# Gated experts: group numbers multiplied in by ScalarE and VectorE per group, and the final combination on VectorE alone

## The diff under test

In the list stage GpSimd no longer multiplies the group numbers in. A group's number is now a constant of the program, and each group has an instruction of its own: 6 of the 8 groups of a batch by ScalarE, behind its copy with the partition numbers, and 2 by VectorE, behind `lane_hot`. In the combination VectorE alone adds both experts' rows to the residual, 64 instructions for 32 tiles; the scratch copy `first` and the adds of GpSimd and VectorE over whole chunks are gone. The rest of the diff adjusts the counts of `consts` (11 to 10).

```diff
@@ list stage @@
-            group_no = sbo("group_no", [P, GROUPS], BF16)
+            group_no = lambda g: float(1 + g % TILES + g // TILES * 2 * TILES)
+            BY_ACT = 6
...
-                    g.iota(group_no[:], [[2 * TILES, 2], [1, TILES]], base=1, channel_multiplier=0, **loose).then_inc(consts, 1)
...
-                    for n in range(GROUPS // BATCH):
-                        pool.wait_ge(hot, 2 * n + 1)
-                        if n >= 2:
-                            pool.wait_ge(hot_used, (n - 1) * BATCH)
-                        g.tensor_tensor(numbered[n % 2][:, :, 0], block_hot[n % 2][:],
-                                        group_no[:, n * BATCH:n * BATCH + BATCH].unsqueeze(2).to_broadcast([P, BATCH, SLOTS]),
-                                        ALU.mult).then_inc(by_group, 1)
@@ TensorE @@
-                            pe.wait_ge(by_group, n + 1)
+                            pe.wait_ge(by_group, n * BY_ACT + BY_ACT)
+                            pe.wait_ge(rest_by_group, (n + 1) * (BATCH - BY_ACT))
@@ ScalarE @@
                         nc.scalar.activation(numbered[n % 2][:, :, 1], block_hot[n % 2][:], ACT.Copy,
                                              scale=part_no[:, 0:1]).then_inc(by_part, 1)
+                        for j in range(BY_ACT):
+                            nc.scalar.activation(numbered[n % 2][:, j, 0], block_hot[n % 2][:, j], ACT.Copy,
+                                                 scale=group_no(n * BATCH + j)).then_inc(by_group, 1)
@@ VectorE @@
+                        dve.wait_ge(hot, 2 * n + 1)
+                        for j in range(BY_ACT, BATCH):
+                            v.tensor_scalar(numbered[n % 2][:, j, 0], block_hot[n % 2][:, j],
+                                            group_no(n * BATCH + j), None, ALU.mult).then_inc(rest_by_group, 1)
@@ combination, GpSimd @@
-                for c in range(CHUNKS - 1):
-                    some = slice(c * EACH, c * EACH + EACH)
-                    pool.wait_ge(weighted, c * EACH + EACH)
-                    pool.wait_ge(added, c * EACH + EACH)
-                    g.tensor_tensor(tiles[:, some], tiles[:, some], first[:, some], ALU.add).then_inc(summed, 1)
@@ combination, ScalarE @@
-                for c in range(CHUNKS):
-                    act.wait_ge(y_loaded[c], 32)
-                    for tile in range(c * EACH, c * EACH + EACH):
-                        s.activation(first[:, tile], y_in[0][:, tile], ACT.Copy,
-                                     scale=r.weight[:, tile, 0:1]).then_inc(weighted, 1)
@@ combination, VectorE @@
                 for c in range(CHUNKS):
                     dve.wait_ge(y_loaded[c], 32)
-                    for tile in range(c * EACH, c * EACH + EACH):
-                        v.scalar_tensor_tensor(tiles[:, tile], y_in[1][:, tile], r.weight[:, tile, 1:2],
-                                               tiles[:, tile], ALU.mult, ALU.add).then_inc(added, 1)
-                some = slice(TILES - EACH, TILES)
-                dve.wait_ge(weighted, TILES)
-                dve.wait_ge(added, TILES)
-                v.tensor_tensor(tiles[:, some], tiles[:, some], first[:, some], ALU.add).then_inc(summed, 1)
+                    for q in range(2):
+                        for tile in range(c * EACH, c * EACH + EACH):
+                            if q:
+                                dve.wait_ge(added, c * EACH + tile + 1)
+                            v.scalar_tensor_tensor(tiles[:, tile], y_in[q][:, tile], r.weight[:, tile, q:q + 1],
+                                                   tiles[:, tile], ALU.mult, ALU.add).then_inc(added, 1)
```

More of the change, by code:

```diff
@@ L1212, in swiglu_experts @@
             spread, ranked, totalled, step = sem("spread"), sem("ranked"), sem("totalled"), sem("step")
+            rest_by_group = sem("rest_by_group")
             hot, by_group, by_part, hot_used = sem("hot"), sem("by_group"), sem("by_part"), sem("hot_used")
@@ L1232, in _ @@
                     g.iota(first_slot[:], [[P, SLOTS]], base=0, channel_multiplier=0, **loose).then_inc(consts, 1)
-                    g.iota(group_no[:], [[2 * TILES, 2], [1, TILES]], base=1, channel_multiplier=0, **loose).then_inc(consts, 1)
                     g.iota(part_no[:], [[1, 1]], base=0, channel_multiplier=1, **loose).then_inc(consts, 1)
-                    pool.wait_ge(consts, 9)
+                    pool.wait_ge(consts, 8)
                     g.affine_select(before[:], before[:], [[1, P]], ALU.is_ge, 0.0, base=-1,
@@ L1253, in _ @@
                     r.tensor(pe)
-                    pe.wait_ge(consts, 11)
+                    pe.wait_ge(consts, 10)
                     pe.wait_ge(masked, 2)
@@ L1278, in _ @@
                     r.scalar(act)
-                    act.wait_ge(consts, 11)
+                    act.wait_ge(consts, 10)
                     for n in range(GROUPS // BATCH):
@@ L1299, in _ @@
                     r.vector(dve)
-                    dve.wait_ge(consts, 11)
+                    dve.wait_ge(consts, 10)
                     ids8 = k.expert_ids[:].unsqueeze(1).to_broadcast([P, TILES, E])
@@ L1374, in swiglu_experts @@
         gathered, scattered = ([sem(f"{n}{i}") for i in range(4)] for n in ("gathered", "scattered"))
-        first = k.y[:].rearrange("p (t c) -> p t c", c=C)
         y_loaded = [sem(f"y_loaded{i}") for i in range(CHUNKS)]
-        weighted, summed = sem("weighted"), sem("summed")
         x_turned, hi_taken, lo_taken = sem("x_turned"), sem("hi_taken"), sem("lo_taken")
```

## The program it belongs to

```python
flat = x.reshape(-1, C)                       # 4096 tokens, C = 128
probs = softmax(flat @ router_w.T)            # 8 experts
topk_probs, topk_idx = top_k(probs, 2)
topk_probs = topk_probs / (sum(topk_probs) + 1e-09)
h1 = einsum('nc,ehc->neh', flat, w1)          # H = 341, padded to 342
h3 = einsum('nc,ehc->neh', flat, w3)
y = einsum('neh,ech->nec', silu(h1) * h3, w2)
out = einsum('ne,nec->nc', gates, y)          # gates: topk_probs at topk_idx
t = t + out
```

## Where the time went without the edit

| | before |
|---|---|
| time, median of 3 runs | 1151.14 us (1150.63 to 1153.52) |
| the profiled execution's own time | 1154.03 us |
| its span | 1152.3 us |
| mean granted TensorE clock | 0.892 |
| PE busy | 908.1 us (79%) |
| DVE busy | 751.9 us (65%) |
| ACT busy | 607.0 us (53%) |
| POOL busy | 295.6 us (26%) |

### Profiler output for the unedited kernel

One profiled execution on the slowest core, in us unless ns is written; L12 is line 12 of the kernel. 1 busy time (PEld: TensorE's weight loads), 2 busy tenths in 40 slices (PEclk: granted clock), 3 DMA queues, 4 the chain that ended last, 5 costly groups with the idle time before them and its releaser, 6 DMA issues. The chain is left out here.

```text
span 1152.3 us, 20557 instructions
## 1 busy us (share of the span) xinstructions
PE 908.1 (79%) x6472; PEld 706.4 (61%) x6474; DVE 751.9 (65%) x1754; ACT 607.0 (53%) x1424; POOL 295.6 (26%) x277
## 2 busy tenths in 40 slices
PE   3499999956365379999970579898989677999998
PEld 3377877844254267888750356566666446777775
DVE  3456667696756934444436658686869746889987
ACT  0044344344414244444434557676767566888885
POOL 1497300043100557777754010102000000000000
PEclk8799999978586579999995679999999788999999
DMA  9704200000001011111123384544530015465440
GB/s 384 296 7 133 83 0 1 1 0 1 1 1 73 1 35 54 50 51 52 51 53 131 87 200 108 120 120 116 130 73 2 1 24 128 101 113 107 91 82 19
DMA packets 37410, 88.70 MB, mean 77 GB/s; under 512 B 6082, under 2 KB 7634, under 8 KB 35944
## 3 DMA queue, kind: packets, MB, share of 16 engines
q1 hardware_dynamic: 32744, 78.52, 25.1%
q0 software_dynamic: 4608, 9.45, 2.9%
HBM read 70.51 MB, written 17.43 MB: 76 GB/s over the span
## 5 line engine op out<-in xcount | busy, mean ns | idle before, releaser
L2189 ACT ACTIVATE f_prob<-psum,f_neg_max 128x128 f32<-128x128 f32 (+7 forms) x128 | 95.4, 746 | 41.8 <-DVE f_neg_max L2124 40.6
L2124 DVE TENSOR_REDUCE f_neg_max<-psum 128x1 f32<-128x128 f32 (+7 forms) x128 | 95.9, 751 | 27.4 <-PE psum L2033 26.3
L1742 ACT ACTIVATE e_hid<-psum,f_b 128x512 f32<-128x512 f32 x128 | 87.7, 690 | 32.3 <-PE psum L90 30.5
L1814 DVE TENSOR_TENSOR e_weighted_lo<-e_weighted,e_weighted_hi 128x512 fp32r<-128x512 f32 x128 | 88.5, 691 | 24.3 <-ACT e_weighted_hi L1748 18.4
L1015 PE MATMUL psum<-ident,y 128*128 128x128 f32 x128 | 34.1, 419 | 83.3 <-ACT y L975 82.7
L2047 PE MATMUL psum<-ident,f_prob 128*128 128x128 f32 x576 | 87.9, 280 | 11.5 <-DVE f_probT L2130 6.0
L1810 DVE TENSOR_TENSOR e_weighted<-e_hid,e_gate_all 128x512 f32<-128x512 f32 x128 | 87.6, 685 | 11.1 <-DMA e_gate_all<-gate_rows 11.1
L1542 DVE TENSOR_TENSOR e_hid<-e_gate,psum 128x342 f32<-128x342 f32 x72 | 36.8, 511 | 81.3 <-ACT e_gate L1496 77.1
L1748 ACT CAST e_weighted_hi<-e_weighted 128x512 fp32r<-128x512 f32 x128 | 78.3, 612 | 8.7 <-DVE e_weighted L1810 8.7
L1015 PEld LDWEIGHTS psum<-ident,y 128*128 128x128 f32 x128 | 22.5, 211 | 94.7 <-ACT y L975 93.8
L1403 POOL DMA_INDIRECT y_rows<-e_y_out,e_scatter_to x72 | 71.0, 987 | 30.0 <-issue 19.8
(11 more groups left out here) (413 smaller groups left out, 2393.2 us busy)
## 6 DMA issues: line engine op xcount, KB each, us to landing
e_gate_all<-gate_rows SPq DMA_DIRECT2D x16, 1024.0 KB, 11.6
conv_xs<-in_x_rows SPq DMA_DIRECT2D x8, 1152.0 KB, 20.1
qk_parts<-y SPq DMA_DIRECT2D x32, 256.0 KB, 3.7
f_q<-qk_parts SPq DMA_DIRECT2D x32, 256.0 KB, 5.3
f_k<-qk_parts SPq DMA_DIRECT2D x20, 256.0 KB, 7.6
conv_taps<-in_taps SPq DMA_DIRECT2D x8, 512.0 KB, 20.6
y<-qk_parts SPq DMA_DIRECT2D x12, 256.0 KB, 4.9
b_stage<-in_w SPq DMA_DIRECT2D x4, 684.0 KB, 4.2
```

The lines of the kernel that those rows point to most:

```text
L1742: s.activation(hid[n % HID][:], ps[:, n % 4], ACT.Gelu, bias=k.f1_b[:, n:n + 1]).then_inc(hid_taken, 1)
L1814: v.tensor_tensor(w_lo[n % RING], weighted[n % RING][:], w_hi[n % RING].bitcast(F32), ALU.subtract).then_inc(lo_ready, 1)
L2124: v.tensor_reduce(neg_max[:, n:n + 1], sc(n), AX.X, ALU.max, negate=True).then_inc(max_ready, 1)
L2189: s.activation(prob[n % 4][:, 0:(n // HEADS + 1) * P], sc(n), ACT.Exp, bias=neg_max[:, n:n + 1], accum_out=total[:, n:n + 1]).then_inc(pro ...
```

## A guess before measuring

GpSimd and VectorE together paced the list batches, and GpSimd's end closed the combination. Gains of 4.0 and 2.9 us gave 1151.1 - 4.0 - 2.9 = 1144.2 us; the stated forecast was 1144.3 us, range 1141.5 to 1148.0 us.

## Timing with the edit

Faster: a run takes 0.64% less time than it did.

| | before | changed |
|---|---|---|
| time, median | 1151.12 us (1150.63 to 1153.52) | 1144.59 us (1141.56 to 1145.99) |
| the profiled execution's span | 1152.3 us | 1144.2 us |
| ratio of the times | | 0.9936, interval 0.9911 to 0.9960 |

The changed kernel is 6.5 us faster. In a second comparison, side by side again, the ratio was 0.9919 (0.9892 to 0.9945), 9.3 us by the medians.

The account below looks back on a forecast made before the run.

Parts of the forecast that it names:

- this mechanism: List stage: VectorE's block_hot took 1.70 us beside GpSimd, 0.76 us before it worked; the change gives the 0.76 us back.
- The step that missed: List stage after the change: ScalarE sets the pace at 2.2 to 2.3 us a batch, 4.0 us less over eight.
- The short copies of ScalarE: List stage: six added ScalarE copies of 72 columns a batch, estimated at 0.25 us each, 1.5 us in all.
- The two short multiplies of VectorE: List stage: VectorE's two added multiplies a batch, put at about 0.3 us together.
- my 2.1 us: List stage: VectorE's need per batch, 0.67 + 1.14 us by its starts and about 0.3 us for two short multiplies.
- my sum: List stage gain: eight batches, each 0.5 us shorter at ScalarE's pace of 2.2 to 2.3 us, 4.0 us less.
- the block ends when GpSimd is done: Combination before the change: GpSimd ends the block at 616.4 + 10.65 = 627.05 us, long after ScalarE.
- 16.6 us from 607.27 us: Combination after the change: VectorE's sixty-four updates take 16.6 us, ending at about 624.1 us, 2.9 us less.

## Afterwards

### Why the prediction held, and where its steps missed

I forecast 1144.3 us, 6.9 us less; measured were 6.5 us in one comparison and 9.3 us in a second one, and by the two stretches of the traces 6.2 + 2.8 = 9.0 us. So the direction and the range held, and the size was too low by 2.1 us of the 9.0. That the first comparison came out within 0.3 us of 1144.3 is luck: its interval allows a gain from 4.6 to 10.2 us.

**The main cause is that GpSimd left both stretches.** With the list part alone changed, the list stretch fell from 27.2 to 21.0 us and the combination stayed at 20.0; with the combination alone changed, it fell to 17.2 us and the lists stayed at 27.2. In the list stage GpSimd's multiply was never only one of two copies that TensorE waited for: it kept VectorE standing. Put back beside the changed kernel, on data that nobody reads, the multiply made a batch 2.93 us instead of 1.98, and the list stretch 28.5 us instead of 21.0, longer than the 27.2 us before the change. The prediction read this mechanism rightly from block_hot, which took 0.76 us before GpSimd worked and 1.70 us beside it. GpSimd's own multiply took 2.06 us beside lane_hot and 1.15 us where VectorE had only a copy from PSUM and a reduction running when it started: where both instructions had two inputs in SBUF, the one that started second took longer. This agrees with the Trainium skill, "SBUF — State Buffer", section "Who interferes with whom": VectorE and GpSimd share a port pair that is held for a whole instruction, and a VectorE instruction with two inputs in SBUF contends for it, as do copies and multiplies by a number in the modes that use both ports.

**The step that missed: who sets the pace of the list stage afterwards.** I said ScalarE, at 2.2 to 2.3 us a batch against VectorE's 2.1, and 4.0 us of gain. It is VectorE, at 1.98 us (0.67 + 1.13 + 0.18 by its starts), and the gain is 6.2 us. Moving two groups from ScalarE to VectorE made a batch 2.16 us and the stretch 1.35 us longer, which it could not do if ScalarE set the pace. Two terms of the sum were mis-sized:
- The short copies of ScalarE. I took 0.25 us from one to the next; they come every (1.01 - 0.25) / 5 = 0.15 us, so ScalarE needs about 1.6 us a batch. I had scaled from copies of 128 columns every 0.29 us, whose scale is a column of weights; the new ones have a constant. The Trainium skill, "ScalarE: Activation LUTs", section "What ACT_TABLE_LOAD costs", has a constant's form at 186 ns + 0.833 ns a column and adds about 93 ns for each operand that is a column. For 72 columns an estimate by it is 246 ns, and the trace has 246 ns.
- The two short multiplies of VectorE. I took about 0.3 us a batch for them; by the starts they cost 0.18 us. With VectorE setting the pace at my 2.1 us the gain would have been 8 x 0.66 = 5.3 us, so this term was needed too.

The right pace in my sum gives 8 x 0.78 = 6.2 us, but not all eight batches gained. In the first one, before the change, GpSimd's multiply did not yet slow VectorE's block_hot and lane_hot, and the change costs it 0.2 us. The other seven gain (2.76 - 1.98) x 7 = 5.4 us. A further 0.9 us lies behind them: the comparison that VectorE makes after the last batch also stood beside GpSimd, 1.69 us, and takes 0.74 us now.

**The combination came out near the forecast, for another reason than the prediction gave.** I forecast 2.9 us, and with this part alone the stretch fell from 20.0 to 17.2 us, 2.8 us. I had read that the block ends when GpSimd is done, at 627.05 us. That is where its drain ended; its last add ended at 623.8 us. From the first update of a tile GpSimd's last add ended 16.5 us later, VectorE's last update now ends 16.9 us later: by the work alone the change would have lost 0.4 us. GpSimd's three adds took 2.35, 6.24 and 3.32 us, the last two beside VectorE, but VectorE's 64 updates take as long in sum as that whole chain. What it gained is GpSimd's drain, which takes 3.2 us at the end of this block and is reached now right behind the last scatter, long before VectorE is done. With a bare wait put back, so that GpSimd reached its drain behind VectorE's last update, the drain took 3.17 us and the stretch 20.6 us, all of the gain and more gone. Reading the end of the drain as the end of GpSimd's work made the sum right and hid the cause. Two sums of the prediction are also slightly off: 16.6 us from 607.27 us is 623.9 us and not 624.1 (measured, the updates take 16.9 us), and its terms add up to 1144.2 us, not the 1144.3 forecast.

That VectorE takes on all of the combination is itself a cost: with ScalarE making the first expert's rows and VectorE adding them eight tiles at a time, still without GpSimd, the stretch took 14.3 us and the kernel 1140.8 us, beside 1144.6 us for the changed kernel. The intervals of the two times overlap; the stretches differ by 2.95 us.

Not settled: between the two stretches the blocks took 0.4 to 0.7 us less in most kernels with the changed list stage (198.3 to 198.6 against 199.0 to 199.1 us), but not with four groups on each engine (199.2 us) or with GpSimd multiplying beside (199.5 us); no run looked into that. And the difference between 6.5 and 9.3 us is within the two intervals; the parts ahead and behind, which nothing changes, differ by up to 2.6 us from one profiled execution to the next. That the indirect DMAs are what makes GpSimd's drain 3.2 us long in this block is argued below and not shown.

### What to carry to other kernels

Before pricing a move away from GpSimd, look at VectorE's rows beside it: a row that has two durations, one with GpSimd working and one without, points to a cost that goes even where GpSimd is off the path. At the end of a stage compare the end of an engine's last instruction with the end of its drain, since the drain can be the part that holds the others. And scale a short instruction only from one with the same kinds of operands, then add up every engine in the loop again: the one that was relieved may be the next to set the pace.

### What the runs showed of the hardware that I had not expected

- In the block with the indirect DMAs GpSimd's drain took 3.17 us behind a bare wait, and in all the other kernels it ended about 3.2 us after GpSimd's last recorded instruction, be it an add, a memset or an indirect DMA. In the list stage, which has no indirect DMA, it ended with GpSimd's last multiply (drain from 401.1, 2.16 us long; multiply from 401.17, 2.06 us long). That the indirect DMA is what makes the difference fits both, but no run took it out of the block.
- An exclusion of VectorE can fall on a very short instruction: a multiply of 72 columns, 0.17 us alone, stood for up to 1.13 us beside GpSimd's multiply, while lane_hot, which had started first, kept its 1.21 us.
